# FFN row scales from row-major fp32 quarters in an eight-core transformer layer

**Trace summary.** One profiled execution on the slowest core, in us unless ns is written; L12 is line 12 of the kernel. 1 busy time (PEld: TensorE's weight loads), 2 busy tenths in 40 slices (PEclk: granted clock), 3 DMA queues, 4 the chain that ended last, 5 costly groups with the idle time before them and its releaser, 6 DMA issues.

```text
span 3853.8 us, 59949 instructions; the slowest of 8 cores (3838.6 to 3853.8 us)
## 1 busy us (share of the span) xinstructions
PE 3680.7 (96%) x18340; PEld 1787.0 (46%) x18340; DVE 2445.5 (63%) x3600; ACT 1198.7 (31%) x1859; POOL 670.8 (17%) x1070
## 2 busy tenths in 40 slices
PE   4899999999999999999979999999999999999896
PEld 1344444444444444444434444444444444444785
DVE  0377887878878788786873333345445656577876
ACT  0045445554454545545550000111111111100110
POOL 4012221221222212221220000111111111111120
PEclk8899999999999999999999999999999999999998
DMA  9744544444443534443274444588996667588875
GB/s 150 118 86 81 99 80 88 82 90 91 89 91 70 96 74 89 79 80 72 56 228 159 153 152 153 175 229 239 235 222 171 200 196 205 157 261 257 251 228 167
DMA packets 198632, 558.67 MB, mean 145 GB/s; under 512 B 25136, under 2 KB 52272, under 8 KB 183088
## 3 DMA queue, kind: packets, MB, share of 16 engines
q0 software_dynamic: 65952, 251.73, 30.2%
q1 hardware_dynamic: 132368, 303.11, 28.3%
HBM read 538.53 MB, written 184.03 MB: 187 GB/s over the span
## 4 chain that ended last, share of the span: by engine, by line
PE 83%; DMA 6%; DVE 5%; issue 3%; ACT 1%; SPq 1%; another core or an unknown queue 1%; POOL 0%; DVEq 0%; ACTq 0%; POOLq 0%
PE pj L387 31%; PE sr L484 25%; PE pj L484 12%; PE sr L413 6%; PE pv L431 5%; DMA out<-ny 3%; DMA xtb<-xt 1%; PE sr L376 1%; SPq L850 1%; DVE tf L623 1%; PE pj L376 1%; DVE yfb L694 1%; DMA xl<-yf_scr 1%; PE sr L440 1%
## 5 line engine op out<-in xcount | busy, mean ns | idle before, releaser
L387 PE MATMUL pj<-xtb,ws 128*128 128x512 bf16 x5760 | 1347.6, 380 | 3.6 <-DVE qt L551 3.4
L387 PEld LDWEIGHTS pj<-xtb,ws 128*128 128x128 bf16 x5760 | 559.7, 98 | 651.6 <-issue 12.3
L484 PE MATMUL sr<-xtb,sgb 128*128 128x512 bf16 (+1 forms) x3456 | 605.1, 337 | 5.9 <-DMA sgb<-sgn_scr 5.7
L484 PE MATMUL sr<-xtb,ws 128*128 128x512 bf16 x2688 | 585.2, 380 | 0.0
L753 ACT ACTIVATE pb<-sr 128x1024 bf16<-128x1024 f32 x384 | 389.2, 1020 | 292.3 <-PE sr L413 161.6
L484 PEld LDWEIGHTS sr<-xtb,sgb 128*128 128x128 fp8e4 x3456 | 339.5, 98 | 269.2 <-issue 10.3
L573 DVE TENSOR_TENSOR acc<-acc,pb 128x512 f32<-128x512 f32 (+1 forms) x512 | 337.5, 659 | 118.7 <-ACT pb L753 56.5
L484 PEld LDWEIGHTS sr<-xtb,ws 128*128 128x128 bf16 x2688 | 263.4, 98 | 318.9 <-issue 3.0
L413 PE MATMUL sr<-qt,kt 128*128 128x512 bf16 (+3 forms) x1280 | 340.6, 348 | 24.0 <-ACT pb L750 10.8
L810 ACT ACTIVATE sq<-xa 128x512 f32<-128x512 f32 x192 | 121.3, 632 | 774.2 <-DVE xa L640 515.4
L576 DVE TENSOR_TENSOR acc<-acc,pb 128x512 f32<-128x512 f32 (+2 forms) x544 | 313.3, 576 | 59.1 <-DVE acc L573 3.2
(11 more groups left out here) (103 smaller groups left out, 3015.0 us busy)
## 6 DMA issues: line engine op xcount, KB each, us to landing
ws<-wo_scr SPq DMA_DIRECT2D x64, 1024.0 KB, 6.4
sgb<-sgn_scr SPq DMA_DIRECT2D x128, 512.0 KB, 6.2
wf<-wf_s POOLq DMA_DIRECT2D x64, 512.0 KB, 5.5
wo_scr<-wo_s POOLq DMA_DIRECT2D x32, 1024.0 KB, 15.7
xn<-xt SPq DMA_DIRECT2D x128, 256.0 KB, 5.6
xa_scr<-xa POOLq DMA_DIRECT2D x128, 256.0 KB, 6.1
xl<-xa_scr SPq DMA_DIRECT2D x128, 256.0 KB, 6.8
y_scr<-ny POOLq DMA_DIRECT2D x128, 256.0 KB, 6.8
```

What stands on the lines that cost most here:

```text
L387: mm = t.matmul(proj_bank(tile), WS[n % 2][:, c * 128:(c + 1) * 128], rows(ch, c), start=(c == 0), stop=(c == IC - 1))
L484: mm = t.matmul(LATE_BANKS[u % 6][:, 0:width(u)], strip(n)[:, c * 128:(c + 1) * 128], rows(k, c, stage), start=(c == 0), stop=(c == IC - 1))
```

**Old kernel.**

| what | value |
|---|---|
| time, median of 3 runs | 3853.76 us |
| profiled execution: its own time / span | 3855.35 us / 3853.8 us |
| TensorE busy (PE) | 3680.7 us, 96% |
| VectorE busy (DVE) | 2445.5 us, 63% |
| ScalarE busy (ACT) | 1198.7 us, 31% |
| VectorE sum of absolute values, L587 | 64 of 3660 ns |
| shares of the chain that ended last | PE 83%, DMA 6%, DVE 5%, issue 3% |
| load of half a weight strip, wf, from issue to landing | 5.5 us (median) |
| load of a sign strip, 512 KB, from issue to landing | 6.2 us (median) |
| granted clock / PE busy, 250 to 500 us | 0.99 / 245.76 us |
| granted clock / PE busy, 3550 to 3600 us | 0.90 / 39.74 us |

**Task.**

```python
row_scale = jnp.clip(jnp.mean(jnp.abs(weight), axis=1), 1e-08, None)
binary_weight = jnp.sign(weight / row_scale[:, None])
out = jnp.einsum('bsi,oi->bso', input, binary_weight)
out = out * row_scale[None, None, :] * scale_param[None, None, :]
...
x = _layernorm(x + _L0_attn_ref(x, wq, wk, wv, wo), axis=-1)   # 32 heads, 8 KV heads, causal, rotary
x = _layernorm(x + _L0_ffn_ref(x, weight, scale_param), axis=-1)
```

**Patch.** The scales are no longer folded by TensorE. The host passes the FFN weight a second time, row-major; SyncE loads a quarter of 128 rows at a time as fp32 (128 x 1024), and VectorE reduces it along the row to one column of partial sums, which three small additions join at the end of attention. The signs are made in quarters too and no longer wait for VectorE. In the slot of the last head, 8 of the 16 early pieces of the output projection come in the first 5 ticks and 8 in the other 15. The statistics of the FFN's third chunk come 4 tiles behind its last tile where they came 1 behind.

```diff
+            if s == NH - 1:
+                some = pieces[8 * i // 5:8 * (i + 1) // 5] if i < 5 else pieces[
+                    8 + 8 * (i - 5) // 15:8 + 8 * (i - 4) // 15]
+            else:
+                some = pieces[i * len(pieces) // n:(i + 1) * len(pieces) // n]
...
-                if i1 in (2, 9):
-                    steps.append(("abs", signed + j, i1 // 9))
-                elif i1 in (4, 11):
-                    steps.append(("sign", signed + j, i1 // 11))
-                elif i1 == 13:
-                    steps.append(("scale", signed + j))
+                if i1 in (2, 6, 10, 14):
+                    steps.append(("sign", signed + j, i1 // 4))
+                elif i1 in (0, 4, 8, 12):
+                    steps.append(("abs", signed + j, i1 // 4))
+                elif i1 in (1, 5, 9, 13):
+                    steps.append(("rowload", signed + j, i1 // 4))
...
-RING = {x: i for i, x in enumerate(x for x in STEPS if x[0] in ("score", "den", "turn", "scale"))}
+RING = {x: i for i, x in enumerate(x for x in STEPS if x[0] in ("score", "den", "turn"))}
...
-SUMS_AT = [x + 2 if i < 6 else x + 1 for i, x in enumerate(LAST_OF)]
+SUMS_AT = [x + (2 if i < 6 else 4 if i == 6 else 1) for i, x in enumerate(LAST_OF)]
...
-        def scale(w):
-            e = RING["scale", w]
-            ring_free(e)
-            t.wait_ge(v_abs, 2 * w + 2)
-            t.matmul(ring_bank(e)[:, 0:1], ABSP[:, 0:128], ONE32[:, 0:1], start=True, stop=False)
-            t.matmul(ring_bank(e)[:, 0:1], ABSP[:, 128:256], ONE32[:, 0:1], start=False,
-                     stop=True).then_inc(t_ring, 1)
...
-        def absolute(w, half):
-            v.wait_ge(l_wf, 16 * (2 * w + half + 1))
-            if w >= 1:
-                v.wait_ge(t_ring, RING["scale", w - 1] + 1)
-            v.tensor_reduce(ABSP[:, half * 128:(half + 1) * 128], WF[:].rearrange("p (c o) -> p o c", c=16),
-                            AX.X, ALU.add, apply_absolute_value=True).then_inc(v_abs, 1)
+        def absolute(w, q):
+            n = 4 * w + q
+            v.wait_ge(l_wr, 16 * (n + 1))
+            v.tensor_reduce(ABSP[:, q * IC + w:q * IC + w + 1], WR[:], AX.X, ALU.add,
+                            apply_absolute_value=True).then_inc(v_abs, 1)
...
-        def sign(w, half):
-            n = 2 * w + half
-            s.wait_ge(v_abs, n + 1)
+        def sign(w, q):
+            n = 4 * w + q
+            s.wait_ge(l_wf, 16 * (n + 1))
...
-        def scale(w):
-            e = RING["scale", w]
-            s.wait_ge(t_ring, e + 1)
-            s.copy(CSC[:, w:w + 1], ring_bank(e)[:, 0:1]).then_inc(a_ring, 1)
...
+        def weight_rows(n):
+            if n >= 1:
+                y.wait_ge(v_abs, n)
+            y.dma_start(out=WR[:], in_=i_wr[n // 4][:, n % 4 * 1024:(n % 4 + 1) * 1024]).then_inc(l_wr, 16)
...
+            if x[0] == "rowload" and x[1:] != (IC - 1, 3):
+                weight_rows(4 * x[1] + x[2] + 1)
...
-        def weights(w, half):
-
-            n = 2 * w + half
+        def weights(n):
+
             if n >= 1:
                 g.wait_ge(a_sgn, n)
-                g.wait_ge(v_abs, n)
-            g.dma_start(out=WF[:], in_=i_wf[w][:, half * 2048:(half + 1) * 2048]).then_inc(l_wf, 16)
+            g.dma_start(out=WF[:], in_=i_wf[n // 4][:, n % 4 * 1024:(n % 4 + 1) * 1024]).then_inc(l_wf, 16)
...
-            elif x[0] == "sign" and x[1:] != (31, 1):
-                weights(*divmod(2 * x[1] + x[2] + 1, 2))
+            elif x[0] == "abs" and x[1:] != (0, 0):
+                weights(4 * x[1] + x[2])
```

More of the change, by code:

```diff
@@ L118, in schedule @@
                 scored.append(p)
-            for x in pieces[i * len(pieces) // n:(i + 1) * len(pieces) // n]:
+            if s == NH - 1:
[3 more added lines that the diff above has]
+                some = pieces[i * len(pieces) // n:(i + 1) * len(pieces) // n]
+            for x in some:
                 steps.append(x)
@@ L200, in build_nc @@
     i_wf = dt("wf_s", [IC, 128, D], F32, kind="ExternalInput").ap()
+    i_wr = dt("wf_r", [IC, 128, D], F32, kind="ExternalInput").ap()
     i_sp = dt("sp", [128, IC], F32, kind="ExternalInput").ap()
@@ L225, in build_nc @@
     l_ws, l_wf, l_sgst, l_att = sems("l_ws", 2), sem("l_wf"), sem("l_sgst"), sems("l_att", 2)
+    l_wr = sem("l_wr")
     l_wo, l_wl, l_sg, l_out = sem("l_wo"), sems("l_wl", 3), sems("l_sg", 4), sem("l_out")
@@ L261, in build_nc @@
     s0.close()
-    WF = ea(nc.sbuf_tensor("wf", [128, D // 2], BF16))
-    SG = ea(nc.sbuf_tensor("sg", [128, D // 2], FP8))
+    WF = ea(nc.sbuf_tensor("wf", [128, D // 4], BF16))
+    SG = ea(nc.sbuf_tensor("sg", [128, D // 4], FP8))
+    WR = ea(nc.sbuf_tensor("wr", [128, D // 4], F32))
     PB = [ea(nc.sbuf_tensor(f"pb{j}", [128, 1024], BF16)) for j in range(3)]
@@ L274, in build_nc @@
     VTS = [ea(nc.sbuf_tensor(f"vts{j}", [128, 512], BF16)) for j in range(2)]
-    ABSP = ea(nc.sbuf_tensor("absp", [128, 256], F32))
+    ABSP = ea(nc.sbuf_tensor("absp", [128, 4 * IC], F32))
     sa.close()
@@ L514, in tensor_program @@
                 turn(x[1])
-            elif x[0] == "scale":
-                scale(x[1])
             elif x[0] == "early":
@@ L599, in vector_program @@
                 absolute(x[1], x[2])
+        v.wait_ge(v_abs, 4 * IC)
+        v.tensor_add(CSC[:], ABSP[:, 0:IC], ABSP[:, IC:2 * IC]).then_inc(v_cs, 1)
+        v.tensor_add(ABSP[:, 2 * IC:3 * IC], ABSP[:, 2 * IC:3 * IC], ABSP[:, 3 * IC:4 * IC]).then_inc(v_cs, 1)
+        v.wait_ge(v_cs, 2)
+        v.tensor_add(CSC[:], CSC[:], ABSP[:, 2 * IC:3 * IC]).then_inc(v_cs, 1)
+        v.wait_ge(v_cs, 3)
         v.wait_ge(a_ring, N_RING)
@@ L604, in vector_program @@
         v.tensor_scalar(CSC[:], CSC[:], 1.0 / D, 1e-8, op0=ALU.mult, op1=ALU.max).then_inc(v_cs, 1)
-        v.wait_ge(v_cs, 1)
+        v.wait_ge(v_cs, 4)
         v.tensor_tensor(CSC[:], CSC[:], SPC[:], op=ALU.mult).then_inc(v_cs, 1)
-        v.wait_ge(v_cs, 2)
+        v.wait_ge(v_cs, 5)
         v.wait_ge(g_att, NG)
@@ L612, in vector_program @@
         v.wait_ge(a_rcp, NG)
-        v.wait_ge(l_sgst, 32 * IC)
+        v.wait_ge(l_sgst, 64 * IC)
         def evacuate(u):
@@ L870, in sync_program @@
         y.dma_start(out=SPC[:], in_=i_sp).then_inc(l_sp, 16)
+        y.wait_ge(t_proj, 12)
+        weight_rows(0)
         for x in STEPS:
-            if x[0] == "norm":
+            if x[0] == "rowload" and x[1:] != (IC - 1, 3):
+                weight_rows(4 * x[1] + x[2] + 1)
+            elif x[0] == "norm":
                 gi = x[1]
@@ L884, in sync_program @@
             elif x[0] == "sign":
-                w, half = x[1], x[2]
-                y.wait_ge(a_sgn, 2 * w + half + 1)
-                y.dma_start(out=d_sg[w][:, half * 2048:(half + 1) * 2048], in_=SG[:]).then_inc(l_sgst, 16)
+                w, q = x[1], x[2]
+                y.wait_ge(a_sgn, 4 * w + q + 1)
+                y.dma_start(out=d_sg[w][:, q * 1024:(q + 1) * 1024], in_=SG[:]).then_inc(l_sgst, 16)
             elif x[0] == "piece" and x[1:] == (N_PROJ - 2, 0):
@@ L910, in sync_program @@
         y.wait_ge(a_rcp, NG)
-        y.wait_ge(l_sgst, 32 * IC)
+        y.wait_ge(l_sgst, 64 * IC)
+        y.wait_ge(v_abs, 4 * IC)
         def item_load(n, m, w):
@@ L997, in gpsimd_program @@
         g.wait_ge(t_proj, 12)
-        weights(0, 0)
+        weights(0)
         g.dma_start(out=d_wo[0], in_=i_wo[0]).then_inc(l_wo, 16)
@@ L1076, in _host_prep @@
         "wq_s": _strips(L0_attn_wq), "wk_s": _strips(L0_attn_wk), "wv_s": _strips(L0_attn_wv),
+        "wf_r": np.ascontiguousarray(L0_ffn_weight.reshape(IC, 128, D)),
         "wo_s": _strips(L0_attn_wo), "wf_s": _strips(L0_ffn_weight),
```

**Predicted.** TensorE, busy 96% of the span, was taken to bound the kernel. Gains of 37 us (scale products) and 13 us (third chunk's statistics), less 8 us of waits, made 42 us less: 3812 us, range 3796 to 3846.

**After the run.** The kernel after took 4010.84 us (median of 6 runs), the one before 3856.05 us beside it: 1.04 times as long, 95% interval 1.0387 to 1.0413.

A forecast was written before the change was run, and what follows sets the result against it.

The forecast's parts named there:

- adverse term: In attention, 64 MB more are read, row loads have three ticks, sign quarters two; 8 us of waits reach TensorE.
- The strongest way to the other side: In attention, row loads land late; VectorE, then exponentials stall about 1 us at each of 128 quarters: 3890 us.
- The scale products: In attention, removing their fp32 passes (19 us), ring and score waits, and slow matmuls after gaps (6 us) saves 37 us.
- The third chunk's statistics: In the FFN, three more 256-wide tiles cover TensorE's wait for sums of squares: 10 us, and 3 us from the clock.
- The early pieces: Output-projection pieces move within the last head and win nothing; loads behind TensorE's 13.6 us wait start unchanged.

**Why the prediction was wrong.**

The prediction was 3812 us, 42 us less, with a chance of 0.02 for a loss of over 2%; the kernel took 155 us (4%) more. Its parts, one by one. A tick is one turn of the schedule's inner loop, about 2.2 us.

**The main cause: sign quarters whose loads have two ticks to land, behind two large loads.** The change cuts each strip's sign work from two halves into four quarters, each with a load, a sign on ScalarE and a store, through single buffers. With the signs put back to halves and the new row path kept (its loads at half their columns, since SBUF had no room) the kernel took 3820 us, 183 us less than the fastest run of the kernel after (4003 us) and 35 us less than the kernel before. With the quarters kept, but each loaded right behind the sign before it (four ticks) and the large loads cut in parts, it took 3859 and 3877 us, 126 to 144 us less. Once in the slot of each head GpSimd issues two loads of 2 MB back to back; DMA share was then 0.90 to 0.95 in the place looked at, and what was issued into it landed late: a sign quarter's load after 18.8 us, a row load on SyncE's queue after 15.5 us, and, in the kernel with the early loads, a 128 KB store behind a row load on SyncE's queue after 16.82 us. The Trainium skill's page "DMA: Bandwidth & Descriptors", section "Issuing engines are not separate DMA queues", says that transfers started by the scalar, sync or gpsimd engine run on the same 16 DMA engines and interleave. The 15.5 us of the row load agree.

A half had five ticks from its load to its reduction and seven to its sign, 11 to 15 us, and a landing in a burst was nearly covered: in all, VectorE waited for it in the kernel before (us in total, times, longest)

```profile
DVE absp L587 <- DMA wf<-wf_s: 17.0, 8, 9.2
```

A quarter has two ticks (4.4 us), and the first one in each slot that makes two strips is issued 0.5 us behind the second large load. ScalarE's program has the exponentials behind the sign, so they stop too: at one such place of the kernel after (304 to 326 us) 17.49 us of ScalarE became 11.94 us of TensorE. TensorE waited 128 us at 13 such places.

**How the quarters cost that much.** Margin against landing, not any one transfer. Loads four ticks ahead gave 3934 us at best, large loads cut in parts 3949 us, each with 50 to 70 us back; both together 3859 us. With the signs in halves a load behind the burst landed after 13.4 us and cost nothing, since its sign came 15.5 us after its issue. With the early loads and a second sign buffer, so that no sign waits for the store before it, the kernel still took 3951 us. With nearly all of the row loads' bytes left out it took 3973 us. The kernel with halves took 37 to 57 us less than the one with quarters and both cures; how much of that is the number of signs and how much the halved rows was not separated.

**The failing step** was the adverse term: row loads have three ticks and "the sign quarters have only two ticks. Small waits of VectorE and ScalarE follow, of which I let 8 us reach TensorE." The mechanism was seen, the size was off by a factor of over 20: the losses in attention were 169 us net, and with the 35 us that the products gave, about 204 us gross. The failure is in the number that the margin was held against, the median landing of 5.5 to 6.2 us. The profile's page of the kernel before showed the output-weight copy landing after 15.7 us (issues, KB each, median us from issue to landing):

```profile
wo_scr<-wo_s POOLq DMA_DIRECT2D x32, 1024.0 KB, 15.7
```

The GpSimd program of the kernel after issues the quarter's load right behind that copy, and in 13 slots it landed there after 14 to 19 us. The transfer to price was the one behind the burst. The strongest way to the other side that the prediction named, 3890 us through late row loads and VectorE, had the right kind of stall, but the wrong loads and 35 of the 155 us.

**The clock.** The prediction charged nothing for the clock on the stall side. After the gap of 11.94 us eight matmuls took 3.47 us in place of 1.89 us, that is about 1.2 GHz in place of 2.4 GHz, and the granted clock from 324 to 340 us was 0.82. Over the run the same projection matmuls took 1369.5 us where they took 1347.6, and all matmuls of attention some 28 us more, under a fifth of the loss. The mean granted clock fell from 0.982 to 0.967 on the slowest core; with the early loads and the large loads in parts together, which took most of the stalls away, it was 0.983 to 0.987 on the cores of the profiled execution. The page "TensorE: Matmul & The Clock Gate" of the Trainium skill, section "What's actually happening", describes these two levels and that idling brings the lower one. The eight slow matmuls behind the 11.94 us gap agree.

**The scale products** (predicted: 37 us, of passes, ring waits and cold matmuls). Right: left out alone on the kernel before, with constant scales, they gave 35 us, 3820 us against 3855 us, and TensorE's waits behind ScalarE's copy of a scale went with them.

**The third chunk's statistics** (predicted: 13 us). Nearly right: TensorE's wait for the sums of squares fell from 13.2 to 2.9 us, and the stretch of late tiles was 10 us shorter; on the kernel before, with this edit and the early pieces alone, it was 11 us shorter.

**The early pieces** (predicted: nothing). Wrong, and by misreading the code. The edit stands under `s == NH - 1`, with the loop's slots counted from 1 to 32; the early output-projection pieces are made in slot 32, so what moves forward are projection pieces of the last head, in the slot before. The description of the change has the same mistake. The first two projection tiles of that slot end earlier, and with them the last use of the first half of the input, into whose place the attention rows are loaded. These loads began 24 us ahead of the last projection's end in place of 20.5 us, and TensorE's wait for the last rows fell from 13.6 to 0.9 us. With the pieces and the statistics edit alone on the kernel before the same wait fell to 6.3 us, and the two together gave about 7 us of time. The transition from the last projection to the first long run of late tiles was 11 us shorter after the change and 5 us shorter in that kernel, which has no such stalls; what made up the rest is not shown.

Not tried: halves of the signs with full row loads, for want of SBUF space. So the price of the second half of the row traffic beside halves is open. Leaving nearly all of it out gave 30 us on the kernel after, in one execution; since the stalls there overlap, that is no bound.

**What to carry to other kernels.**

Hold the distance between a load and its use against the landing time in the worst place, behind the largest loads that share the DMA engines, and not against the median of that load. Cutting a background job into more pieces on an in-order engine multiplies the places where it can block the work behind it; here it cost little only where the pieces' margin came near to the landing time in a burst. When a wait is removed and the time hardly moves, look for the next transfer in the same burst before trying a third cure.

**What the runs showed of the hardware.**

- A 128 KB store from SyncE issued 3.6 us behind two 2 MB casting loads from GpSimd took 16.82 us to land (median of the sign stores: 2.0 us before, at 256 KB, and 3.6 us after, at 128 KB). A 512 KB row load stood 0.4 us ahead of it on SyncE's queue and landed after 16.0 us; what the store would have taken without it is not shown. In the kernel after, a row load that SyncE issued 3.2 us behind the two, with nothing of its own queue ahead in the burst, landed after 15.5 us (median of the row loads: 5.1 us). A separate issuing engine gave no protection.
- Cutting two 2 MB loads into eight of 512 KB, one per 2.2 us, did not lower the total wait of the small transfers among them (392 us in 75 places, 454 us in 96). It made each of them shorter: alone that gave some 50 us back, together with more margin 126 to 144 us.
- For the same weight, row-wise absolute sums of fp32 (128x1024 to 128x1, 1.21 us each) took VectorE 155.3 us in all, and the strided ones of bf16 (128x2048 to 128x128, 3.66 us each) 234.2 us. Which of layout, type and number of results makes the difference was not separated.
